# Expert weights converted in 192 small pieces, issued at an even pace through attention

**Trace summary.** One profiled execution on the slowest core, in us unless ns is written; L12 is line 12 of the kernel. 1 busy time (PEld: TensorE's weight loads), 2 busy tenths in 40 slices (PEclk: granted clock), 3 DMA queues, 4 the chain that ended last, 5 costly groups with the idle time before them and its releaser, 6 DMA issues.

```text
span 2451.0 us, 54152 instructions; the slowest of 8 cores (2381.2 to 2451.0 us)
## 1 busy us (share of the span) xinstructions
PE 1922.5 (78%) x20458; PEld 1154.1 (47%) x20610; DVE 684.0 (28%) x1399; ACT 1236.3 (50%) x1842; POOL 311.7 (13%) x295
## 2 busy tenths in 40 slices
PE   1787458568868857895988698888749999999997
PEld 0344224334434423452445344554436667767775
DVE  2355225224323321331233111120252222222222
ACT  0033226337647735784888688989602222222222
POOL 2000200200200200010001000010013333333321
PEclk9899779889979968997999899998969999999999
DMA  9322883882892699949615999241336555565540
GB/s 202 88 79 79 148 138 116 150 141 88 179 169 92 151 144 167 176 139 139 158 74 148 140 163 169 90 157 71 130 120 233 189 184 192 194 233 188 183 154 23
DMA packets 111943, 354.10 MB, mean 144 GB/s; under 512 B 18768, under 2 KB 35536, under 8 KB 102224
## 3 DMA queue, kind: packets, MB, share of 16 engines
q0 software_dynamic: 59824, 190.51, 38.0%
q1 hardware_dynamic: 51584, 151.20, 20.7%
q10 hardware_dynamic: 288, 8.92, 0.9%
HBM read 661.49 MB, written 134.55 MB: 325 GB/s over the span
## 4 chain that ended last, share of the span: by engine, by line
PE 47%; DMA 21%; ACT 16%; DVE 7%; issue 7%; ACTq 0%; DVEq 0%; another core or an unknown queue 0%; SPq 0%; POOLq 0%
ACT pT_sb L1029 16%; DMA v_buf<-v_hbm 12%; PE PS L703 12%; PE PO L718 11%; DMA k_hbm<-k_stage 6%; PE PS L629 6%; PE PO L644 5%; DMA x_g<-x_in 2%; PE PB L595 2%; PE PA L590 2%; PE PB L590 2%; PE PA L595 1%; PE PB L599 1%; DVE bn_sb L730 1%; PE PA L593 1%
## 5 line engine op out<-in xcount | busy, mean ns | idle before, releaser
L1029 ACT ACTIVATE pT_sb<-PS 128x1024 bf16<-128x1024 f32 (+3 forms) x1152 | 1047.1, 966 | 607.3 <-PE PS L629 587.5
L629 PE MATMUL PS<-q_buf,k_buf 64*128 64x512 bf16 (+3 forms) x2304 | 452.2, 386 | 233.8 <-DMA v_buf<-v_hbm 193.5
L644 PEld LDWEIGHTS PO<-v_buf,pT_sb 128*128 128x128 bf16 x8448 | 404.6, 100 | 317.1 <-issue 179.3
L644 PE MATMUL PO<-v_buf,pT_sb 128*128 128x65 bf16 x8448 | 467.6, 197 | 94.9 <-DVE attn_tm L826 65.9
L629 PEld LDWEIGHTS PS<-q_buf,k_buf 64*128 64x128 bf16 x2304 | 120.0, 93 | 309.6 <-issue 256.1
L496 POOL TENSOR_TENSOR x_sb<-x_sb,bo_sb 128x1024 f32<-128x1024 f32 x32 | 74.2, 2349 | 1396.7 <-DMA x_sb<-x_in 1396.7
L1053 ACT ACTIVATE h_buf<-PS,w_even 128x128 bf16<-128x128 f32 x320 | 89.7, 374 | 245.4 <-PE PS L703 157.9
L812 DVE TENSOR_TENSOR pT_sb<-pT_sb,tri_s 128x256 bf16<-128x256 bf16 x256 | 71.7, 295 | 459.9 <-ACT pT_sb L1029 459.6
L1053 ACT ACTIVATE h_buf<-PS,w_odd 128x128 bf16<-128x128 f32 x320 | 89.7, 374 | 215.5 <-PE PS L703 135.6
L703 PE MATMUL PS<-xT_sb,w_even 128*128 128x128 bf16 x2560 | 154.1, 220 | 10.5 <-issue 9.3
L703 PE MATMUL PS<-xT_sb,w_odd 128*128 128x128 bf16 x2560 | 152.0, 219 | 9.4 <-issue 9.4
(11 more groups left out here) (157 smaller groups left out, 1533.7 us busy)
## 6 DMA issues: line engine op xcount, KB each, us to landing
w_hbm<-w POOLq DMA_DIRECT2D x16, 4096.0 KB, 87.5
x_g<-x_in SPq DMA_DIRECT2D x16, 1024.0 KB, 12.4
x_sb<-x_in SPq DMA_DIRECT2D x8, 2048.0 KB, 10.7
row_hbm<-x_sb SPq DMA_DIRECT2D x8, 2048.0 KB, 7.8
v_buf<-v_hbm SPq DMA_DIRECT2D x8, 1056.0 KB, 8.0
row_hbm<-xn_tm SPq DMA_DIRECT2D x8, 1024.0 KB, 5.3
k_buf<-k_hbm SPq DMA_DIRECT2D x8, 1024.0 KB, 5.2
v_hbm<-v_stage SPq DMA_DIRECT2D x7, 1056.0 KB, 9.4
```

The costliest lines, as they stand in the source:

```text
L629: e.matmul(PS01[:, n % 2, h2, d * 128:512], k_buf[hs, par, at:at + 128], q_buf[hs, qc % 2, fc, d * 128:512], start=True, stop=True).then_i ...
L644: i = e.matmul(PO[:, h2, qt, 0:65], pT_sb[:, n % NPT, h2, qt * 128:(qt + 1) * 128], v, start=n == unit0[u] and qt == 0, stop=n == unit0[u ...
L1029: e.activation(pT_sb[:, n % NPT, :, d * 128:512], PS01[:, n % 2, :, d * 128:512], AF.Exp).then_inc(s_exp, 1)
```

**Timings so far.**

- time, median of 3 runs (lowest to highest): 2499.91 us (2478.02 to 2571.76)
- profiled execution: time; span of its slowest core (core 4): 2452.74 us; 2451.0 us
- PE busy; ACT busy; DVE busy; POOL busy: 1922.5; 1236.3; 684.0; 311.7 us
- exp, `pT_sb` L1029: x1152: 1047.1 us busy, 966 ns each
- conversion DMAs `w_hbm<-w`: 16 of 4096 KB: median 87.5 us from issue to landing
- stores `k_hbm<-k_stage`: 56 of 128 KB: median 18.8 us
- loads `v_buf<-v_hbm` of 528 KB to 1056 KB: medians 6.6 to 12.7 us
- scores on PE, first and last start: 106.9 and 1754.1 us

**Computes.**

```python
def _L0_attn_ref(x, Wq, Wkv, Wo, bo):          # 16 heads of 64, N = 4096, D = 1024
    ...
    s = jnp.einsum('bhid,bhjd->bhij', q * scale, k)
    gm = jax.lax.stop_gradient(jnp.max(s, axis=-1, keepdims=True))
    p = jnp.where(causal_mask, 0.0, jnp.exp(s - gm))
    out = jnp.einsum('bhij,bhjd->bhid', p, v) / (jnp.sum(p, axis=-1, keepdims=True) + EPS)
    ...
    return out @ Wo + bo
def _L0_ffn_ref(x, Wr, br, W1, b1, W2, b2):    # E = 8 experts, H = 2048
    ...
    expert = jnp.argmax(probs, axis=-1)
    h = jax.nn.relu(jnp.einsum('td,edh->teh', tokens, W1) + b1[None])
    y = jnp.einsum('teh,ehd->ted', h, W2) + b2[None]
    ...
x = x + _L0_attn_ref(_layernorm(x), ...)
x = x + _L0_ffn_ref(_layernorm(x), ...)
```

**Modification.** The 16 conversion DMAs of 4 MB (32768 KB of bfloat16 written for `W1`, as much for `W2`) become 192: for each expert 8 of a [128 x 2048] block of `W1`, then 16 of a [128 x 1024] block of `W2`. Each row is split in stretches of 512 elements (2 KB read, 1 KB written); before, a stretch was a whole row (8 KB read and 4 KB written for `W1`, 4 KB and 2 KB for `W2`). Piece `i` waits for the scores of unit 32 + i * 992 / 192, so one goes out every 5.17 units, from the start of chunk 1 to unit 1024. The bias additions stand between the pieces, 8 units before their chunk ends; the biases of the experts are copied by two DMAs at the end in place of 16.

```diff
-CONVERT = ((), (0,), (1,), (2,), (3, 4), (5,), (6, 7))
...
-    NCV = 4 * NE
+    NCV = 24 * NE + 2
+    CONVERT_FROM, CONVERT_TO = unit0[8], unit0[60]
...
-        for qc in range(NG):
-            e.wait_ge(s_xb, 16 * (qc + 1))
-            for qt in range(4):
-                e.tensor_tensor(x2_sb[:, qt, :], x2_sb[:, qt, :], bo_sb[:], ALU.add).then_inc(s_xbo, 1)
-            if qc < NG - 1:
-                for ex in CONVERT[qc]:
-                    convert(e, ex)
+        add_bias(e, 0)
+        qc = 1
+        for i in range(NE * 24):
+            n = CONVERT_FROM + i * (CONVERT_TO - CONVERT_FROM) // (NE * 24)
+            if n >= unit0[8 * qc + 8] - 8:
+                add_bias(e, qc)
+                qc += 1
+            e.wait_ge(s_s, 2 * n)
+            convert(e, i // 24, i % 24)
+        for qc in range(qc, NG):
+            add_bias(e, qc)
+        for table, at, bias in ((w1_hbm, 4 * HFF, b1_l), (w2_hbm, 8 * DM, b2_b)):
+            e.dma_start(table.rearrange("(e p) c -> p e c", p=128)[:, :, at:], bias.rearrange("e p c -> p e c")
+                        ).then_inc(s_cv, 16)
...
-    def convert(e, ex):
+    def convert(e, ex, i):
         sl = slice(ex * 128, (ex + 1) * 128)
-        e.dma_start(w1_hbm[sl, 0:4 * HFF].bitcast(BF16).rearrange("p (c h) -> p c h", h=HFF),
-                    w1[ex].rearrange("(c p) h -> p c h", p=128)).then_inc(s_cv, 16)
-        e.dma_start(w2_hbm[sl, 0:8 * DM].bitcast(BF16).rearrange("p (c d) -> p c d", d=DM),
-                    w2[ex].rearrange("(c p) d -> p c d", p=128)).then_inc(s_cv, 16)
-        e.dma_start(w1_hbm[sl, 4 * HFF:W1C], b1_l[ex]).then_inc(s_cv, 16)
-        e.dma_start(w2_hbm[sl, 8 * DM:W2C], b2_b[ex]).then_inc(s_cv, 16)
+        if i < 8:
+            to, rows_in = w1_hbm[sl, i * HFF // 2:(i + 1) * HFF // 2], w1[ex, i * 128:(i + 1) * 128, :]
+        else:
+            i -= 8
+            to, rows_in = w2_hbm[sl, i * DM // 2:(i + 1) * DM // 2], w2[ex, i * 128:(i + 1) * 128, :]
+        e.dma_start(to.bitcast(BF16).rearrange("p (s h) -> p s h", h=512),
+                    rows_in.rearrange("p (s h) -> p s h", h=512)).then_inc(s_cv, 16)
+
+    def add_bias(e, qc):
+        e.wait_ge(s_xb, 16 * (qc + 1))
+        for qt in range(4):
+            e.tensor_tensor(x2_sb[:, qt, :], x2_sb[:, qt, :], bo_sb[:], ALU.add).then_inc(s_xbo, 1)
```

**Outcome.** The kernel now needs 6.9% less time.

| | before | after |
|---|---|---|
| runs compared | 2464.1 to 2499.9 us | 2306.8, 2310.4 us |
| ratio of times, 95% interval | | 0.9306, 0.9145 to 0.9468 |
| span of the slowest core (profiled execution) | 2451.0 us (core 4) | 2308.6 us (core 1) |
| start to first score, on that core | 106.9 us | 102.7 us |
| first to last score | 1647.2 us | 1496.6 us |

The kernel is faster by 6.9%. Runs in which one half of the chip took over 1% longer at a lower granted clock, or that took over 1.5% longer than the fastest, are left out of the times and ratios here (the median with them, 2418.7 us, is not used). The difference of the two spans, 142.4 us, is 4.2 us before attention, 150.6 us in it and -12.4 us behind it. The last part is no effect that can be pinned on the change: core 1 took 666 us for it before and core 4 took 671 us after, so it differs from core to core by more.

The account below looks back on a forecast made before the run. In attention PE and ACT alternate closely, stopped in bursts by K and V loads while conversion fills the DMA engines. 2500 less 175 us (160 waits, 15 clock) plus 10 for new interference gives 2335 us, range 2285 to 2420.

Parts of the forecast that it names:

- The size: Whole kernel: forecast 2335 us from 2500 us, range 2285 to 2420, chance 0.90 of faster by over 2%.
- The saved waits: PE in attention, waiting for V loads and the K staging ring: about 55 of 214 us stay, saving 160 us.
- The reason given for what is left: Attention: remaining 55 us of waits are some 3 us at each chunk 1 short lookahead, 5 us at each chunk boundary.
- The load on the DMA engines: Attention: conversion takes 424 us of 16 engines, loads and stores some 24%; a little over half used, pieces 2 to 4 us.
- The rival: Attention: 1 KB packets cost 0.214 us each, fill engines 877 us, every load waits; about 2560 us, slower-by-over-2% chance 0.04.
- The clock: PE in attention's starved stretches: the lower clock, 0.77 and 0.80 instead of 0.93, gives back an estimated 15 us.

**Why the prediction was right, and which of its terms were not.**

**The cause of the gain is the pace, more exactly the amount of conversion that goes out at a time.** With the 192 small pieces put back into the old bursts (and the bias additions back to their old place) the kernel took 1.0054 (0.9953 to 1.0155) of the time before, and PE waited 195.0 us for V loads again, against 193.5 us before and 60.8 us in the changed kernel. With 4 MB spread evenly in 16 steps the ratio was 0.9639, in 192 steps 0.9306. Small pieces issued 4 MB at a time behaved nearly as whole 4 MB conversions: 79 and 75 us of waits for V, 1532 and 1540 us from the first to the last score, where the even stream has 57 and 1489 us (means of 8 cores, one execution each). The pace doesn't make the typical load faster. Over the 56 loads of V the median rose from 8.8 to 9.8 us; those of over 20 us fell from 13 to 4, and for three of these four PE did not wait.

**The size was right.** Forecast: 2500 - 175 + 10 = 2335 us, a ratio of 0.934. Measured: 0.9306, and 2307 and 2310 us. The forecast saved 165 us from 2500 us; the saving measured is 172 us from 2481 us, the mean of the comparable runs before.

**The saved waits.** The forecast kept 55 of 214 us of waits for V loads and the K staging ring; 62 us were left (60.8 + 1.1 us). The 152 us saved answer to the 151 us by which attention got shorter between the two slowest cores. In the mean of cores the waits for V fell by 125 us, those for the staging ring by 17 us and attention by 146 us.

**The reason given for what is left was wrong in part, and its total came out partly by luck.** The forecast kept 55 us: about 3 us at each short lookahead of chunk 1 and 5 us at each chunk boundary. On the slowest core 26.0 us of the 60.8 do lie in chunk 1 (five waits), but none at a later chunk boundary. The other 34.8 us are three waits in the middle of chunks 2, 3 and 5. These three and the longest of chunk 1 ended with a load of V that SyncE had issued just behind a load of 2 MB of `x_sb` (the rows to which GpSimd adds the bias), a neighbour that the forecast doesn't have. Every chunk from 1 to 6 has such a load; the V load behind it, on the slowest core:

| chunk | issued behind `x_sb` by | took | lookahead, estimated | PE waited |
|---|---|---|---|---|
| 1 | 3.7 us | 19.0 us | 10 us | 10.6 us |
| 2 | 1.7 us | 19.0 us | 14 us | 7.3 us |
| 3 | 4.1 us | 19.1 us | 16 us | 4.0 us |
| 4 | 7.9 us | 18.7 us | 19 us | 0 |
| 5 | 1.5 us | 40.2 us | 25 us | 23.5 us |
| 6 | 8.6 us | 23.2 us | 26 us | 0 |

The lookahead, the time between the issue of a load and its first use, is an eighth of the chunk's measured length less the four units that pass before the load is issued. PE waits where the load takes longer than that, and more the further it goes beyond. The worst pair, both issued at 962 to 964 us (DMA view of 960 to 965 us):

```profile
x_sb<-x_in SPq DMA_DIRECT2D x1, 2048.0 KB, 33.6
v_buf<-v_hbm SPq DMA_DIRECT2D x1, 792.0 KB, 40.2
```

With the whole conversion moved behind attention, the lookahead, the boundaries and the `x_sb` loads were still there, and PE waited 2.6 us for V on the slowest core. So the waits that are left need the stream: it slows loads while the pieces are in flight, and most of the waiting (45.4 of 60.8 us) is for loads that meet an `x_sb` load besides. Attention took 1396 us without it and 1489 us with it, a difference of 93 us, of which 54 are waits for V (57 against 3 us in the mean of cores). Of the other 39 us some 22 are PE's own busy time for the same matmuls (1243 us against 1265 us, at a granted clock of 0.95 against 0.92). The rest was not told apart; the bias additions, moved back in that kernel too, can have a share in it. These busy times, and those of the clock below, are means of the six cores whose matmul records are complete.

**The load on the DMA engines was sized too low.** The forecast scaled 27 us of engine time for 4.27 MB to 424 us for all, added 24% for loads and stores, and came to a little over half. Measured was 0.67 over attention (0.73 and 0.85 in two windows). In the stream GpSimd's queue took 499 us of the engines for 71.4 MB (the conversion and 4.3 MB of biases), about 469 us for the conversion alone, so most of the miss lies with the loads and stores: 32% instead of 24% (means of cores). Single pieces landed in 5.1 and 10.0 us (medians), not in 2 to 4 us. Engine time is also no fixed price for a byte: with nothing beside it the conversion kept the engines 99.1% busy, ran at 107 GB/s (64.31 MB in 600 us), which is 9.2 us for each MB against 7.0 us in the stream, and held up the expert stage for 650.1 us. The miss did no harm, since attention lasts 1497 us.

**The rival fell on two counts.** It said that 1 KB packets cost as much each as 2.1 KB ones, 0.214 us, and so saturate the engines. First, the change makes no 1 KB packets: its 512-element stretches are contiguous, and over attention the packets of GpSimd's queue hold 2.5 KB on average (71.38 MB in 28720), against 2.7 KB before. Second, with pieces arranged so that the stretches truly were short (103264 packets on that queue in the whole span instead of 62304), the kernel took 0.9369 (0.9286 to 0.9451) of the time before, not to be told from the changed one. Each packet more took an estimated 0.03 us of an engine (77 us of all 16 for 40960 packets). The rival wrongly took it from the change that the descriptors are short; nothing of the gain hangs on them.

**The clock.** The forecast gave 15 us for it. The granted clock over attention rose from 0.89 to 0.92, and PE's busy time for the same matmuls fell from 1275 to 1265 us. So the term was worth some 9 us at most, if all of that is the clock's; no run changed the clock alone.

**What to carry to other kernels.**

A background transfer of fixed volume cost least here when it was issued evenly and in small portions: 4 MB portions at an even pace gave half of the gain, 256 to 512 KB portions all of it, and small portions in bursts none. Average DMA use told nothing of this: the share was 0.64 before and 0.67 after, the waits 181 and 57 us. Nor did the median load (8.8 and 9.8 us). Count the loads that take longer than their lookahead, and look at what was issued just ahead of them: here most of the waiting that is left is for loads behind the 2 MB loads of `x_sb`. Moving or splitting those was not tried. Tie the pace to progress of the compute engine (here a wait on the scores' counter), and check in the packet counts that a "short descriptor" is one.

**What the runs showed of the hardware.**

**An even stream slows the typical load more than bursts do.** Loads of 1056 KB of V landed in 7.6 us (median) with no conversion beside them, in 8.0 us with the bursts and in 12.0 us with the even stream, at a DMA share of 0.67 over attention; those of 924 KB in 7.5, 9.9 and 15.6 us. Not every size goes this way: those of 792 KB took 12.7 us with the bursts and 9.4 us with the stream. Over all 56 loads the medians are 6.5, 8.8 and 9.8 us, and the longest took 15.5, 49.7 and 40.2 us.

**GpSimd's bias additions can hold a VectorE instruction.** The change moved them from when their data lands to the last units of a chunk. In the changed kernel one group shows on VectorE and GpSimd (start us, us, what; the first from VectorE's timeline, the second from GpSimd's):

```profile
489.62 9.36 DVE L825 TENSOR_TENSOR pT_sb<-pT_sb,tri_s 128x256 bf16<-128x256 bf16 x2 [2.32 <-ACT pT_sb L1042]
```

```profile
489.40 9.23 POOL L560 TENSOR_TENSOR x_sb<-x_sb,bo_sb 128x1024 f32<-128x1024 f32 x4
```

A mask multiplication that takes 284 ns in the median took up to 9160 ns, as long as the four additions beside it. Its group before and after:

```profile
L812 DVE TENSOR_TENSOR pT_sb<-pT_sb,tri_s 128x256 bf16<-128x256 bf16 x256 | 71.7, 295 | 459.9 <-ACT pT_sb L1029 459.6
```

```profile
L825 DVE TENSOR_TENSOR pT_sb<-pT_sb,tri_s 128x256 bf16<-128x256 bf16 x256 | 86.0, 351 | 340.5 <-ACT pT_sb L1042 340.1
```

That is 14.3 us more in all, and the longest wait of PE for `attn_tm` rose from 4.8 to 8.1 us. In a kernel with the additions back where they were and the conversion behind attention, the mean was 296 ns. The Trainium skill, page "SBUF — State Buffer", section "Who interferes with whom", states that a VectorE instruction with two inputs in SBUF contends with a GpSimd instruction that reads SBUF. This trace agrees, and the multiplication was held for all four additions rather than for one of 2.3 us. What this costs in the kernel's time was not measured alone.

**Idle TensorE drops to the lower clock.** While the conversion ran alone and TensorE had nothing to do for 530 us, the granted clock was 0.50, its lower level of 1.2 GHz; in the expert stage that followed it was 0.98.
